# First attention of a gated two-layer block: shared values made by one tensor_tensor per group, or by four tensor_scalars that also write row sums

**Profiler page.** One profiled execution on the slowest core, in us unless ns is written; L12 is line 12 of the kernel. 1 busy time (PEld: TensorE's weight loads), 2 busy tenths in 40 slices (PEclk: granted clock), 3 DMA queues, 4 the chain that ended last, 5 costly groups with the idle time before them and its releaser, 6 DMA issues. The chain is left out here.

```text
span 1792.0 us, 29591 instructions
## 1 busy us (share of the span) xinstructions
PE 1474.2 (82%) x7697; PEld 1064.3 (59%) x7713; DVE 1265.6 (71%) x2513; ACT 835.5 (47%) x1712; POOL 649.9 (36%) x1120
## 2 busy tenths in 40 slices
PE   3898884899899999999999983099999647777388
PEld 2676663476677777777777752077777535555233
DVE  5555553478878888888888864367777628889587
ACT  3222221443445554554445531354555347777388
POOL 0011112134444444444444424146666601111198
PEclk9899997799999999999999987599999868899699
DMA  6688886111111111111111103835455354542045
GB/s 216 154 200 202 199 196 145 40 41 59 65 65 64 63 63 63 58 57 57 52 51 53 60 24 104 294 114 151 145 153 150 115 185 149 164 143 69 25 182 193
DMA packets 92226, 205.31 MB, mean 115 GB/s; under 512 B 13200, under 2 KB 13200, under 8 KB 92176
## 3 DMA queue, kind: packets, MB, share of 16 engines
q1 hardware_dynamic: 80016, 164.62, 31.9%
q0 software_dynamic: 12160, 40.09, 5.9%
HBM read 120.29 MB, written 84.39 MB: 114 GB/s over the span
## 5 line engine op out<-in xcount | busy, mean ns | idle before, releaser
L740 ACT ACTIVATE attend_weights<-attend_score,attend_shift 120x512 f32<-120x512 f32 x256 | 172.8, 694 | 68.0 <-DVE attend_shift L844 68.0
L722 ACT ACTIVATE attend_x_t_hi<-attend_turns 128x512 fp32r<-128x512 f32 x128 | 74.7, 600 | 203.2 <-PE attend_turns L579 203.1
L1047 POOL TENSOR_SCALAR attend_spread<-attend_moments 128x1 f32<-128x1 f32 x64 | 15.1, 235 | 405.6 <-DVE attend_moments L937 404.4
L844 DVE TENSOR_REDUCE attend_shift<-attend_score 120x4 f32<-120x2048 f32 x64 | 146.1, 2283 | 3.3 <-PE attend_score L616 3.3
L74 PE MATMUL experts_sums<-experts_w_hi,experts_x_t_lo 128*128 x288 | 120.3, 418 | 14.1 <-DVE experts_inner L1272 7.1
L816 DVE TENSOR_TENSOR attend_x_t_lo<-attend_turns,attend_x_t_hi 128x512 fp32r<-128x512 f32 x128 | 86.6, 687 | 53.9 <-ACT attend_x_t_hi L722 52.5
L76 PE MATMUL experts_sums<-experts_w_hi,experts_x_t_hi 128*128 x288 | 113.5, 394 | 0.0
L75 PE MATMUL experts_sums<-experts_w_lo,experts_x_t_hi 128*128 x288 | 112.9, 392 | 0.0
L74 PE MATMUL attend_sums<-attend_x_t_hi,wq_lo 128*128 128x512 f32 x256 | 107.2, 419 | 1.4 <-DVE attend_x_t_lo L816 1.4
L74 PE MATMUL attend_sums<-wo_hi,attend_out_t_lo 128*128 128x512 f32 x256 | 104.5, 408 | 2.7 <-DVE attend_out_t_lo L837 2.7
L74 PE MATMUL attend_sums<-wg_hi,attend_x_t_lo 128*128 128x512 f32 x256 | 104.6, 409 | 2.3 <-DVE attend_x_t_lo L816 2.3
(11 more groups left out here) (265 smaller groups left out, 4281.2 us busy)
## 6 DMA issues: line engine op xcount, KB each, us to landing
experts_x<-routed SPq DMA_DIRECT2D x72, 258.0 KB, 3.2
x<-results SPq DMA_DIRECT2D x16, 1028.0 KB, 7.2
prepare_x<-in_x SPq DMA_DIRECT2D x16, 1024.0 KB
attend_x<-in_x SPq DMA_DIRECT2D x16, 1024.0 KB
out_x<-x SPq DMA_DIRECT2D x64, 256.0 KB
experts_raw<-in_L_ffn_We SPq DMA_DIRECT2D x8, 1024.0 KB, 5.5
v_pairs<-prepare_v SPq DMA_DIRECT2D x16, 480.0 KB
k_pairs<-prepare_k_t SPq DMA_DIRECT2D x16, 480.0 KB
```

The source lines that it names most:

```text
L722: act.activation(out, turns[:, bank], ACT.Copy).then_inc(S[done], 1)
L740: act.activation(weights[0:KEYS, m % 2, g, :], score[0:KEYS, g, :], ACT.Exp, bias=shift[0:KEYS, m % 2, g:g + 1], accum_out=total[0:KEYS, m ...
L844: dve.tensor_reduce(shift[0:KEYS, m % 2, :], score[0:KEYS], AX_X, ALU.max, negate=True).then_inc(S["shifted"], 1)
L1047: pool.tensor_scalar(spread1[:, i:i + 1], moments1[:, i, 1:2], EPS, None, ALU.add).then_inc(S["spread1_made"], 1)
```

**Old kernel.**

| what | value |
|---|---|
| median of 3 runs | 1802.07 us (1791.46 to 1804.3) |
| the profiled execution, its own time | 1793.78 us |
| the profiled execution, its span | 1792.0 us |
| PE busy | 1474.2 us (82%) |
| PEld busy | 1064.3 us (59%) |
| DVE busy | 1265.6 us (71%) |
| ACT busy | 835.5 us (47%) |
| POOL busy | 649.9 us (36%) |
| mean granted TensorE clock | 0.925 of full speed |

**Computes.**

```
q = layernorm(x) @ Wq + bq;  k, v = split(ctx @ Wkv + bkv)      # 16 heads of 32
scores = einsum('bhqd,bhkd->bhqk', q, k) / sqrt(32)
attn = softmax(scores, axis=2)                                  # over the 512 queries, per key
x = x + tanh(g_xattn[0]) * (einsum('bhqk,bhkd->bhqd', attn, v) @ Wo + bo)
```

**Change tried.** One tensor_tensor over the four heads of a group (120 x 128, the share broadcast along the 32 elements of a head) becomes four tensor_scalars, one for each head (120 x 32), whose scalar is the share of the head, one number per partition. Each also writes the sum of its 32 results to v_sums, which nothing reads. The semaphore v_ready now rises four times for a group, and its two waits count accordingly.

```diff
+        v_sums = mem.sbuf("v_sums", [P, 2, GROUP])
...
             def load_values(b):
-                wait(sp, S["v_ready"], GROUPS * b)
+                wait(sp, S["v_ready"], HEADS * b)
...
             def weigh(uses, b, m):
...
-                pe.wait_ge(S["v_ready"], GROUPS * b + m + 1)
+                pe.wait_ge(S["v_ready"], HEADS * b + GROUP * (m + 1))
...
             def share_values(b, m):
...
-                dve.tensor_tensor(v_shared[0:KEYS, m % 2], v[0:KEYS, m * P:(m + 1) * P].rearrange("p (g d) -> p g d", d=HEAD),
-                                  share[0:KEYS, m % 2, :].unsqueeze(2).broadcast_to([KEYS, GROUP, HEAD]), ALU.mult
-                                  ).then_inc(S["v_ready"], 1)
+                for g in range(GROUP):
+
+                    at = m * P + g * HEAD
+                    dve.tensor_scalar(v_shared[0:KEYS, m % 2, g, :], v[0:KEYS, at:at + HEAD], share[0:KEYS, m % 2, g:g + 1],
+                                      None, ALU.mult, ALU.add, accum_out=v_sums[0:KEYS, m % 2, g:g + 1]
+                                      ).then_inc(S["v_ready"], 1)
```

**Predicted.** The prediction took TensorE to bound the kernel where the change acts. To the 1802 us median it added 0.35 us times 16 batches, 5 to 6 us, less a little for VectorE's gain: 1806 us, range 1794 to 1821 us.

**Effect.** Slower: a run takes 1.8% more time than it did.

| what | before | after |
|---|---|---|
| median | 1801.99 us (4 runs, 1791.46 to 1804.3) | 1832.2 us (4 runs, 1831.51 to 1834.77) |
| profiled execution, span | 1792.0 us | 1830.5 us |
| DVE busy, instructions | 1265.6 us, 2513 | 1279.7 us, 2961 |
| PE busy | 1474.2 us | 1493.8 us |

The ratio is 1.0182, 95% interval 1.0141 to 1.0223: slower, and outside the range that was forecast; whether by more or less than 2% the interval leaves open. Every ratio in this document is taken from the fast executions alone, and so can differ a little from the quotient of the medians shown, which count the few slow ones too. VectorE is busy only 14 us longer, while the span of the profiled execution grew by 38.5 us. That is more than the 30.2 us between the medians, because the profiled execution of the kernel before, at 1793.78 us, was one of its shorter ones.

What follows compares the result with a forecast made beforehand.

Steps and rivals of the forecast that it cites:

- VectorE has room: Steady part of the first attention: TensorE busy 43.67 us of 44, VectorE 35.42, so most VectorE gains or losses are hidden.
- an idle time of 0.40 us: Last group of a batch: TensorE idles 0.40 us before loads at 644.83, so a longer VectorE step is passed on whole.
- the four multiplications with their accumulator reads: Last group's set: four tensor_scalars, starts 0.08 to 0.19 us apart, end after 0.51 to 0.84 us, against 0.29 us before.
- 0.35 us per batch: Last group's set: taken from 0.2 to 0.55 us more than now; times 16 batches, 5 to 6 us.
- the other three sets: Rest of a batch's sets: taken as free; the one at 624.06 has 0.71 us of idle VectorE time behind it.
- something slows the two-input form: Set at 624.06: took 0.67 us instead of 0.29; the new form may escape the slowing, but that lies off the path.
- The strongest way to a slower kernel: Each head's accumulator read delays the next multiplication: set 1.4 us, 1.1 us lost at the tight place, about 1825 us.

**Why the prediction was wrong.**

The forecast was 1806 us, range 1794 to 1821 us; the change took 1832.2 us, ratio 1.0182.

**The main cause is one that the forecast did not have: the fetching of VectorE's code at the loop's jump.** The change makes the body of VectorE's loop in this stage 56 instructions longer (307 for 251). From then on, VectorE stands for 6.2 us behind each of the five jumps back, 31.4 us in all, while the queue of instructions brings 5 packets of code per pass; TensorE stands for 4.7 to 4.9 us of it and then runs some microseconds at a granted clock of 0.50 (1.2 GHz). Counted from the batches: five at 53.5 us for the usual 47.0 are 32.6 us, and the five behind them, at 47.0 to 48.3 us, 4.4 us more: 37 us. Experiments on another chip, where the kernel before takes 1777.17 us, isolate it. The old work, with only satisfied waits added until the body was as long, took 1806.56 us (1.0171), with the same five standstills. The same kernel with 56 more instructions ahead of the loop took 1763.72 us, without them. The whole change, with the same 56 instructions ahead of the loop, which move the body to another place, took 1772.66 us (0.997), with no standstill; those 56 instructions in the kernel before, on a third chip, changed nothing (1.0012). So length and place decide together. The Trainium skill, "Runtime: NRT & Kernel Launch", section "Instruction fetch mechanics", describes this: most engines hold two pages of 256 instructions, and a jump to a page outside them waits for a fetch. Worked out from its figures, as an estimate, a body of 251 instructions lies in two pages wherever it begins, and one of 307 in two or three according to where it begins; that the long body stood at one place and not at the other agrees with it. In one point the traces differ: the section speaks of blocks of 16 KB, and VectorE's code comes here in single packets of 8 KB, some of them 45 us apart. Where the blocks begin, and how many are held, no run here shows.

Point by point:

- "VectorE has room, so most of what it gains or loses there is hidden; the change costs only where TensorE waits for the shared values." This was the failing step. It treated VectorE as a sum of busy times, and its sum had no term for anything else. Its loop had no room in another respect, its length in instructions at this place: the five standstills and what follows them took 37 us. 7 more instructions per group could be counted from the diff.
- The forecast read an idle time of 0.40 us ahead of the product with the last group's values as TensorE's. It was that of the weight loads alone; the matmul ahead ran until this product began. TensorE had no idle time there, and the point is tight nevertheless: in the new form it stands for 0.39 us.
- The forecast had the four multiplications with their accumulator reads end after 0.51 to 0.84 us. That was right: they start 0.17 us apart, each accumulator read runs beside the next multiplication, and the last read ends after 0.75 us. VectorE's next work starts 0.46 us later than behind the old form, and TensorE's product with the last group 0.47 us later.
- The forecast had this cost 0.35 us per batch, at one place, 5 to 6 us in all. That was too small by half. The batches without a jump went from 46.2 to 47.0 us, 0.8 us each, some 12 us in 15 batches. Of the 0.8 us, 0.47 us is that delay of TensorE. The new form in the second group alone, which was taken as free, cost about 0.4 us per batch, so that the other three sets are free was wrong too. If the two add, they are about the whole; no run has the new form in the last group alone.
- The forecast said that something slows the two-input form (the tensor_tensor), that the new form may escape it, and that this lies off the path. The first two hold. The new form escapes: none of its 256 instructions took over 0.25 us. But it wasn't off the path: GpSimd held the old form for 6.51 and 6.13 us in two batches, which lasted 52.3 and 53.4 us for 46.2. Their end is a gain of 13.3 us (52.3 + 53.4 - 2 x 46.2), which the other two terms outweigh. With the new form in that group alone the kernel took 1767.47 us beside 1774.93 us (0.9953). The forecast read a mild case (0.67 us) and not the maximum of 6508 ns in the same instruction's durations.
- The strongest way to a slower kernel was put at 1825 us, through accumulator reads that make the next multiplication wait. They don't; that 1825 lies near the measured 1832.2 us is chance.

The sum by batches. The same batch begins and the same ends the count in the profiled runs, 13 batches apart, first before, then after:

```profile
371.19 0.17 DVE L861 COPY attend_scales<-x_scales 128x8 f32<-128x8 f32 x1
...
985.26 0.17 DVE L861 COPY attend_scales<-x_scales 128x8 f32 x1
```

```profile
369.04 0.16 DVE L865 COPY attend_scales<-x_scales 128x8 f32<-128x8 f32 x1
...
1017.16 0.31 DVE L865 COPY attend_scales<-x_scales 128x8 f32 x1
```

That is 614.1 us before and 648.1 us after, 34.0 us more. The terms: 37 us of fetches, 13 x 0.8 = 10.4 us of work on the path, less 13.3 us of GpSimd's hold: 34.1 us. The terms were read from these same batches, so it is no surprise that they add up. A better test is the change with its loop moved, where the first term is gone: 10.4 - 13.3 = -2.9 us, and its 13 batches took 611.5 us, 2.6 us less than before. Of the 38.5 us between the two profiled executions 4.5 us lie outside these batches and are not explained.

What stays open: why batches alternate by up to 0.5 us in the kernel of the change with its loop moved (46.8 and 47.3 us), and by which wait the new form in the second group costs its 0.4 us.

**What to carry to other kernels.**

Count the instructions that a change adds to each engine's loop body, not only their microseconds: look for idle time "issue" on the first instruction behind a jump, once per pass, and for packets of the instruction queue within the loop. If they are there, the cheapest test is to put some instructions that run once ahead of the loop. And look at the maximum of an instruction's duration, not at its median alone: the multiplication that takes 0.29 us and twice over 6 us was held while another engine was at work.

**What the runs showed of the hardware.**

- The jump back to code that had to be fetched again cost VectorE 6.2 to 6.4 us, five times of five, and TensorE some microseconds at 1.2 GHz in addition.
- Four plain tensor_scalars of 120 x 32 (0.68 us together) took up to 7.5 us beside GpSimd's run of eight instructions, and the same with row sums were never held (249 ns at most for one). The kernel without the row sums, which is less work, took 5.4% more than the kernel before.
- VectorE can be held over several of GpSimd's instructions in a row: in the kernel before, one tensor_tensor began at 478.22 in the middle of the normalizations and ended at 484.35, behind the fourth addition (484.20). In 12 other batches of that kernel the same tensor_tensor came through within 0.64 to 0.90 us, as at 624.06, where it ended 0.25 us behind the instruction then running, while GpSimd had more to do. What decides between the two, no run here shows.
